# Wide third attention: stacked score products, transfers on SyncE, rotating score banks

## The edit

Before a pass, SyncE copies with 24 transfers the three query parts and the three key parts that belong together below one another, into 96 partitions of a query stack and a key stack for each group of heads. Eight more partitions hold the negative head indicators (loaded once for each of three stack buffers) and the shift (4 transfers a pass). One matmul over 96 partitions then stands for the three products of a maxima use, and one over 104 partitions for the three products and the shift of a step. The uses of banks 0 to 5, products among them (now in two halves of two banks), go through three pairs in turn; products wait only for the pair, no longer for the exponentials of the whole step before. The maxima of a pass are split into parts at once instead of tile by tile, the maxima uses are placed differently in the steps, and the late routing after the stage uses banks 6 and 7.

```diff
+        q_stack_2, key_stack_1 = under("stack_a", [4 * 512, HR * RG * K], skip=[2 * NT * ROW])
+        key_pieces_a = under("key_pieces_a", [HR * K, HR * K], skip=[2 * NT * ROW + 4 * 512 + RG * HR * K])
...
+        q_stack_0 = under("q_stack_0", [4 * 512], skip=[2 * B * HR * K])[0]
+        q_stack_1, key_stack_0 = under("stack_b", [4 * 512, RG * HR * K], skip=[6 * B * HR * K])
+        key_piece_b = under("key_piece_b", [HR * K], skip=[2 * B * HR * K + 4 * 512])[0]
+        key_piece_c = under("key_piece_c", [HR * K], skip=[6 * B * HR * K + 4 * 512 + RG * HR * K])[0]
+        q_stacks = [q_stack_0, q_stack_1, q_stack_2]
+        key_stacks = [key_stack_0, key_stack_1]
+        key_stack_2 = [key_piece_b, key_piece_c] + key_pieces_a
...
+            def q_stack(i):
+                return q_stacks[i % 3][:, :].rearrange("p (r n) -> p r n", r=RG)
+
+            def key_stack(i, r):
+                if i % 3 == 2:
+                    return key_stack_2[r][:, :]
+                return key_stacks[i % 3][:, r * HR * K:(r + 1) * HR * K]
+
+            stack_rows = [sem(f"stack_rows{n}", 16 * 24 * len(range(n, passes, 3))) for n in range(3)]
+            stack_ones = [sem(f"stack_ones{n}", 16 * RG) for n in range(3)]
+            stack_shift = sem("stack_shift", 16 * RG * passes)
...
-                parts = [[], [], []]
+                parts = [[], [], [], []]
                 if k == 0:
-                    parts[0] += pairs(i + 1, (2,))
-                    parts[1] += pairs(i + 1, (3,))
+                    parts[0] += pairs(i + 1, (3,))
+                    parts[1] += pairs(i + 1, (4,))
+                    parts[3] += pairs(i + 1, (5,))
                 if k == 1:
-                    parts[0] += pairs(i + 1, (4, 5))
-                    parts[1] += pairs(i + 1, (6,))
-                    parts[2] += pairs(i + 1, (7,))
+                    parts[0] += pairs(i + 1, (6,))
+                    parts[1] += pairs(i + 1, (7,))
+                    if i + 1 < passes:
+                        parts[3].append(("turn", i + 1))
                     if b is not None:
-                        parts[2].append(("ss", b))
+                        parts[3].append(("ss", b))
                 if k == 2:
-                    if i + 1 < passes:
-                        parts[0].append(("turn", i + 1))
+                    parts[0] += pairs(i + 2, (0,))
+                    parts[1] += pairs(i + 2, (1,))
                     if b is not None:
-                        parts[0].append(("y", b))
-                    parts[1] += pairs(i + 2, (0,))
-                    parts[2] += pairs(i + 2, (1,))
+                        parts[2].append(("y", b))
+                    parts[3] += pairs(i + 2, (2,))
...
+                return 2 * (uses.index(use) % 3)
...
+            def loaded_rows(i):
+                return stack_rows[i % 3].sem, stack_rows[i % 3].at(16 * 24 * (i // 3 + 1))
+
+            def sync(sp):
+                def keys(i):
+                    b, s = divmod(i, sets)
+                    sp.wait_ge(kb_ready.sem, kb_ready.at(2 * sets if b == 0 else 4 * sets))
+                    if i >= 3:
+                        sp.wait_ge(prod_ready.sem, prod_ready.at(6 * (i - 2)))
+                    for m, u_k in enumerate((0, 0, 1)):
+                        for r in range(RG):
+                            dims, at = slice(32 * r, 32 * r + 32), slice(32 * m, 32 * m + 32)
+                            sp.dma_start(key_stack(i, r)[at, :].bitcast(F32), kb[dims, s, u_k, b, :, :].rearrange("p h k -> p (h k)").bitcast(F32))\
+                                .then_inc(stack_rows[i % 3].sem, 16)
+
+                def queries(i):
+                    b, s = divmod(i, sets)
+                    up, low = q[s]
+                    sp.wait_ge(q_ready.sem, q_ready.at(sets * b + s + 1))
+                    for m, half in enumerate((up, low, up)):
+                        for r in range(RG):
+                            dims, at = slice(32 * r, 32 * r + 32), slice(32 * m, 32 * m + 32)
+                            sp.dma_start(q_stack(i)[at, r, :].bitcast(F32), half[dims, 512 * b:512 * b + 512].bitcast(F32))\
+                                .then_inc(stack_rows[i % 3].sem, 16)
+
+                def ones(n):
+                    for r in range(RG):
+                        sp.dma_start(key_stack(n, r)[96:96 + 2 * HR, :].bitcast(F32), minus_head[0:2 * HR, :].bitcast(F32)).then_inc(stack_ones[n].sem, 16)
+
+                def shift_rows(i):
+                    sp.wait_ge(shift_ready.sem, shift_ready.at(i + 1))
+                    for r in range(RG):
+                        sp.dma_start(q_stack(i)[96:96 + 2 * HR, r, :].bitcast(F32), shiftT[32 * r:32 * r + 2 * HR, :].bitcast(F32)).then_inc(stack_shift.sem, 16)
+
+                sp.wait_ge(constants.sem, constants.at(1))
+                ones(1)
+                for (read, n_read), load in zip(frees, (keys, queries)):
+                    sp.wait_ge(read.sem, read.at(n_read))
+                    load(0)
+                ones(0)
+                keys(1)
+                queries(1)
+                ones(2)
+                shift_rows(0)
+                for i in range(2, passes + 1):
+                    if i < passes:
+                        keys(i)
+                        queries(i)
+                    shift_rows(i - 1)
...
-                    for m, (half, u_k) in enumerate(((up, 0), (up, 1), (low, 0))):
-                        for r in (2 * h, 2 * h + 1):
-                            dims = slice(32 * r, 32 * r + 32)
-                            last = nc.tensor.matmul(PS[:, 4 + r % 2, 0:HR * K], half[dims, t * P:t * P + P], kb[dims, s, u_k, b, :, :],
-                                                    start=m == 0, stop=m == 2)
+                    j, h = divmod(p, 2)
+                    pe.wait_ge(*loaded_rows(i))
+                    for r in (2 * h, 2 * h + 1):
+                        last = nc.tensor.matmul(PS[:, bank_of(("max", u)) + r % 2, 0:HR * K], q_stack(i)[0:96, r, j * P:j * P + P],
+                                                key_stack(i, r)[0:96, :], start=True, stop=True)
                     last.then_inc(max_psum.sem, 1)
 
                 def turn(i):
-                    pe.wait_ge(rows_ready.sem, rows_ready.at(TG * (i + 1)))
+                    pe.wait_ge(rows_ready.sem, rows_ready.at(i + 1))
                     for j in range(TG):
-                        last = nc.tensor.transpose(PS[:, 4, j * P:j * P + P], max_rows[:, j, :, :].rearrange("p g c -> p (g c)"), ident)
+                        last = nc.tensor.transpose(PS[:, bank_of(("turn", i)), j * P:j * P + P], max_rows[:, j, :, :].rearrange("p g c -> p (g c)"), ident)
                     last.then_inc(turn_psum.sem, 1)
 
-                def products(n):
+                def products(n, h):
                     i, k = divmod(n, 3)
-                    b, s = divmod(i, sets)
-                    up, low = q[s]
-                    w, at, cols = WIDE[k], WIDE_AT[k], slice(512 * b, 512 * b + 512)
-                    if n:
-                        pe.wait_ge(exp_ready.sem, exp_ready.at(n))
-                    for m, (half, u_k) in enumerate(((up, 0), (up, 1), (low, 0))):
-                        for r in range(RG):
-                            dims = slice(32 * r, 32 * r + 32)
-                            nc.tensor.matmul(PS[0:w, r, :], kb[dims, s, u_k, b, :, :].rearrange("p h k -> p (h k)")[:, at:at + w], half[dims, cols],
-                                             start=m == 0, stop=False)
-                    if k == 0:
-                        pe.wait_ge(shift_ready.sem, shift_ready.at(i + 1))
-                    for r in range(RG):
-                        dims = slice(32 * r, 32 * r + 32)
-                        last = nc.tensor.matmul(PS[0:w, r, :], minus_head[dims, at:at + w], shiftT[dims, :], start=False, stop=True)
+                    w, at = WIDE[k], WIDE_AT[k]
+                    if k == 0 and h == 0:
+                        pe.wait_ge(stack_shift.sem, stack_shift.at(16 * RG * (i + 1)))
+                        pe.wait_ge(stack_ones[i % 3].sem, stack_ones[i % 3].at(16 * RG))
+                    for r in (2 * h, 2 * h + 1):
+                        last = nc.tensor.matmul(PS[0:w, bank_of(("prod", 2 * n + h)) + r % 2, :], key_stack(i, r)[0:96 + 2 * HR, at:at + w],
+                                                q_stack(i)[0:96 + 2 * HR, r, :], start=True, stop=True)
                     last.then_inc(prod_ready.sem, 1)
...
-                read, n_read = sums_read
-                pe.wait_ge(read.sem, read.at(n_read))
+                for read, n_read in frees:
+                    pe.wait_ge(read.sem, read.at(n_read))
+                lead["transpose_group"](pe, 3)
+                lead["project"](pe, 2)
                 for use in head:
+                    if use == ("max", 0):
+                        pe.wait_ge(q_ready.sem, q_ready.at(2 * sets))
                     if use == ("turn", 0):
```

(119 more changed lines are left out.)

49 lines of the change are left out of this document (21 added, 28 removed).

## The program it belongs to

```python
def _L2_xattn_ref(query, key, value, ...):
    q1 = _split_heads(query @ q1_w.T, B, Nq)
    q2 = _split_heads(query @ q2_w.T, B, Nq)
    ...
    attn1 = softmax(einsum('bhqd,bhkd->bhqk', q1, k1) * SCALE, axis=-1)
    attn2 = softmax(einsum('bhqd,bhkd->bhqk', q2, k2) * SCALE, axis=-1)
    diff_attn = attn1 - lambda_full * attn2
    x = einsum('bhqk,bhkd->bhqd', diff_attn, v1)
    ...
    x = x * rsqrt(mean(x * x, axis=-1) + EPS) * norm_w
    return x @ proj_w.T + proj_b
x = x + _L2_xattn_ref(_layernorm(x), ctx_1024, ctx_1024, ...)
```

## The kernel as it stood

| | |
|---|---|
| median of 3 runs | 1191.11 us |
| the profiled execution's own time | 1187.65 us |
| its span | 1185.8 us |
| mean granted clock of TensorE | 0.885 of full speed |
| TensorE matmuls busy | 972.9 us (82%) |
| VectorE busy | 581.3 us (49%) |
| ScalarE busy | 512.0 us (43%) |
| exponentials of the third attention | 48, from 532.4 to 707.1 us |

### One profiled run, no edit

One profiled execution on the slowest core, in us unless ns is written; L12 is line 12 of the kernel. 1 busy time (PEld: TensorE's weight loads), 2 busy tenths in 40 slices (PEclk: granted clock), 3 DMA queues, 4 the chain that ended last, 5 costly groups with the idle time before them and its releaser, 6 DMA issues. The chain is left out here.

```text
span 1185.8 us, 19765 instructions
## 1 busy us (share of the span) xinstructions
PE 972.9 (82%) x7400; PEld 781.0 (66%) x7400; DVE 581.3 (49%) x1650; ACT 512.0 (43%) x947; POOL 396.0 (33%) x372
## 2 busy tenths in 40 slices
PE   4888999999988999869888884689557886299992
PEld 3566899999977989744444443689535554288882
DVE  7875411211275333644545446245298775444443
ACT  2665644434455434323433330455345552155552
POOL 4544200000042003400000045355646557645552
PEclk9999999999997999957977675699869997599997
DMA  9999900000000000000000001666310001345543
GB/s 351 189 186 187 196 1 2 1 1 1 1 2 1 1 1 1 1 1 1 1 1 1 1 24 36 187 191 218 85 42 1 1 1 37 118 148 189 165 154 107
DMA packets 70573, 83.97 MB, mean 71 GB/s; under 512 B 5297, under 2 KB 57528, under 8 KB 70352
## 3 DMA queue, kind: packets, MB, share of 16 engines
q1 hardware_dynamic: 64336, 72.17, 25.1%
q0 software_dynamic: 4992, 8.45, 2.1%
q10 hardware_dynamic: 1152, 2.10, 0.5%
HBM read 52.34 MB, written 32.18 MB: 71 GB/s over the span
## 5 line engine op out<-in xcount | busy, mean ns | idle before, releaser
L2711 ACT ACTIVATE hT<-PS,par 128x512 f32<-128x512 f32 x200 | 136.6, 689 | 175.0 <-PE PS L2615 173.4
L2751 DVE SCALAR_TENSOR_TENSOR X<-PS,wts,X 128x128 f32<-128x128 f32 x272 | 76.5, 344 | 218.6 <-PE PS L2634 218.6
L2634 PEld LDWEIGHTS PS<-regA,hT 128*128 128x128 f32 x1024 | 119.1, 192 | 3.1 <-issue 0.5
L2634 PE MATMUL PS<-regA,hT 128*128 128x128 f32 x1024 | 119.5, 275 | 0.0
L1524 POOL TENSOR_TENSOR score<-score,mx 128x1232 f32<-128x1232 f32 x32 | 72.0, 2251 | 91.0 <-DVE mx L1395 91.0
L2382 PE MATMUL PS<-q_up,halves 128*112 128x256 f32 (+1 forms) x276 | 85.8, 311 | 8.8 <-DVE hT L2491 8.7
L1024 DVE TENSOR_REDUCE mx<-PS 128x8 f32<-128x616 f32 x64 | 51.0, 798 | 78.4 <-PE PS L908 78.0
L2613 PE MATMUL PS<-x_up,w_halves 128*128 128x512 f32 x200 | 87.0, 435 | 0.2 <-ACT hT L2711 0.2
L1117 ACT ACTIVATE hT<-PS 103x1024 f32<-103x1024 f32 (+1 forms) x48 | 47.2, 1020 | 83.0 <-PE PS L934 82.9
L2614 PE MATMUL PS<-x_low,w_halves 128*128 128x512 f32 x200 | 79.9, 400 | 0.0
L2383 PE MATMUL PS<-q_up,halves 128*112 128x256 f32 (+1 forms) x276 | 79.9, 289 | 0.0
(11 more groups left out here) (353 smaller groups left out, 2183.7 us busy)
## 6 DMA issues: line engine op xcount, KB each, us to landing
regA<-L3f_w SPq DMA_DIRECT2D x23, 704.0 KB, 4.1
regB<-L2f_w SPq DMA_DIRECT2D x23, 578.0 KB, 4.0
L2f_sorted_x<-empty_row SPq DMA_DIRECT2D x8, 1161.0 KB, 19.8
L3f_sorted_x<-empty_row SPq DMA_DIRECT2D x8, 1161.0 KB, 19.7
regA<-L0f_w SPq DMA_DIRECT2D x4, 768.0 KB, 17.0
regA<-L2f_sorted_x SPq DMA_DIRECT2D x23, 129.0 KB, 3.6
regB<-L3f_sorted_x SPq DMA_DIRECT2D x23, 129.0 KB, 4.0
par<-params SPq DMA_DIRECT2D x1, 2637.0 KB, 13.7
```

The source lines that it names most:

```text
L2634: last = nc.tensor.matmul(PS[:, 4 + n % 2, j * P:j * P + P], hT[0:rows, n % 2, k, j * P:j * P + P], w2[0:rows, e, k, :], start=k == 0, sto ...
L2711: nc.scalar.activation(hT[:, n % 2, k, :], PS[:, i % 4, :], c["act"], bias=pc(f"{tag}_b1")[:, col:col + 1]).then_inc(h_ready.sem, 1)
L2751: nc.vector.scalar_tensor_tensor(X[:, t, :], PS[:, 4 + n % 2, j * P:j * P + P], wts[:, t, e:e + 1], X[:, t, :], ALU.mult, ALU.add)\
```

## Timing with the edit

The kernel now needs 1.1% less time.

| | before | changed |
|---|---|---|
| median of 15 runs | 1189.75 us (1187.17 to 1194.62) | 1181.53 us (1166.24 to 1187.9) |
| ratio to before, 95% interval | | 0.9888 [0.9861, 0.9915] |
| profiled execution, its span | 1187.65, 1185.8 us | 1185.0, 1183.0 us |
| first and last start of the stage's 48 exponentials | 532.4, 707.1 us | 534.7, 700.4 us |
| TensorE matmuls busy, whole span | 972.9 us | 958.5 us |

The kernel became 8 us faster by the medians and 13 us by the ratio, where 38 us were forecast; measured again later it was 9 us by the ratio (0.9925). The ratio leaves out the four slowest executions, and the profiled one, 1185.0 us, is among these four. Its times also scatter over 22 us, three times as far as before.

A forecast was written before the change was run, and what follows sets the result against it. TensorE was taken to bound the stage. Products 6, maxima 27, bank rotation 6 and head 3 gave 42 us, less 4 for a lower clock: 38 us, so 1153 us, range 1130 to 1177.

The forecast's parts named there:

- idle time and clock: In the stage, rotating bank pairs take some 6 us of TensorE's roughly 20 us idle time; 4 us off for lower clock.
- a lower clock in new gaps: Deduction of 4 us from the summed gain of 42 us, for a lower granted TensorE clock.
- TensorE bounds the stage: In the changed stage TensorE ends the waits, busy 35.65 of 44, 44.76 of 50 and 50.86 of 58 us.
- Products: Score matmuls of a step, sixteen before, four over 104 rows after: some 0.25 us saved in each of 24 steps, 6 us.
- the 1.18 us that I compared with: Time taken for a step's sixteen score matmuls before the change, 614.64 to 615.82 us, at the high clock.
- Maxima: In 64 uses for the maxima six matmuls become two: 0.35 to 0.6 us each, 22 to 38 us, say 27.
- the 1.15 us of the forecast: Time taken for a whole maxima use before the change at the low clock; two matmuls should take about 0.55 us.
- Rotating banks: Three bank pairs used in turn in the stage take away some 6 us of TensorE's roughly 20 us idle time.
- The head: Before the first product, rotating pairs save some 6 us, of which the first stacks' transfers take back 3 to 4.
- all but the first should be hidden: 28 small transfers a pass, one landing after 3.4 us, hide behind passes of about 22 us with threefold stacks.
- The way to a slower kernel that I named: About 1 us per transfer in one queue: passes need 28 us instead of 22, about 1230 us; chance of slower 0.09.

## Review

### Why the forecast of 38 us was wrong

The main cause: the changed kernel makes TensorE stand idle seven times ahead of the values matmuls, six times for 2.6 to 3.0 us, because VectorE's division by the sums now comes behind both reductions of maxima of its step and no longer behind the first. That is 17.8 us of waiting for the quotient, against 4.3 before, and in an execution of 1177.4 us TensorE's clock was at the lower level behind each of the six long waits, for some 6 us behind the one looked at closely. With two useless matmuls in each of these waits the kernel took 1165.4 us instead of 1181.5, and the granted clock over the steps (from the first exponential of the stage to the last) rose from 0.77 to 0.90; with the same matmuls directly behind the values it took 1185.4 us at a clock of 0.80. With the division put one reduction earlier it took 1170.3 us. So 11 to 16 us of the expected gain were lost in a wait that the forecast did not look for.

The step that failed is the one on idle time and clock. The forecast said that bank pairs in rotation would take away 6 of TensorE's 20 us of idle time, and it set aside 4 us for a lower clock in new gaps. It counted matmuls and banks, and passed over the new order of VectorE's work, which the diff shows. What the runs showed: the rotation did take away the waits for maxima (17.3 us before, in pieces of at most 1.3 us), but the waits for the quotient took their place. TensorE's idle time over the steps did not fall, it was 22.6 us before and 26 to 28 us afterwards, and the clock stayed at the 0.76 it had before (0.74 and 0.77 in two executions). The change did not bring the low clock, which was there already, but its new waits kept the kernel there, for with them filled the clock was 0.90. The best kernel reaches 0.92.

That TensorE bounds the stage was right. On the swings of its clock, the Trainium skill describes such a case (TensorE: Matmul & The Clock Gate, "A second HAM failure mode: psum-queue depth-cycling"): a kernel whose matmul groups were parted by short idle times swung between the two clock levels. The trace agrees: 1.93 us for the values behind a wait of 2.66 us, 1.07 us behind one of 0.41.

Point by point, by the terms of the sum:

- Products, 6 us forecast: 0.92 us a step instead of 1.01 at the high clock, 1.80 instead of 1.97 at the low one, so 2 to 4 us in 24 steps. Sixteen matmuls over 32 partitions ran four side by side, so four over 104 partitions take nearly as long; the 1.18 us that I compared with was the time to the end of the last one, which overlaps the next work.
- Maxima, 27 us forecast: 0.39 us a use instead of 0.62 at the high clock, 0.51 instead of 1.07 at the low one, so 15 us for 64 uses at the high clock and 36 at the low one. The mechanism was right for one use (the 1.15 us of the forecast for a use at the low clock ran to the end of its last matmul; from start to start it was 1.07). But with the scores computed as before, no transfers and the banks in rotation, the steps took only 17 to 20 us longer, where products and maxima together were to bring 33: work on different groups of 32 partitions overlapped there. And a kernel that keeps the high clock gets less still. With the division one reduction earlier in both, the steps differed by 4 us.
- The stacks and their transfers together: the kernel without either took 1184.3 us, 3 us more than with both. With the earlier division it took 1162.3 us without stacks and 1170.3 with them, so there they cost 8 us.
- Rotating banks, 6 us forecast: much too small as the price of this part alone. With stacks but fixed banks the kernel took 1208.6 us, 27 us more than the changed one. Only 6 us of this is more idle time in the steps; the rest is clock, 0.63 instead of 0.77.
- The head, the time up to the first exponential, a net gain of 3 us forecast: a loss of 2 us against the kernel before, and 11 us against the same kernel without transfers (first exponential at 534.7 us, 532.4 before, 523.6 without). The step that failed is "all but the first should be hidden": one transfer holds SyncE 0.63 us whatever its size, the shift's four stood behind 28 others, and TensorE also waited 8 us for the second pass's stacks and 4 to 5 us for the third's. Issuing the second keys earlier brought the first exponential to 526.2 us, and 4 us of it to the end; in the kernel with the waits filled, 6 us.
- In the later passes the transfers are hidden, as forecast: with 60 of them left out, the keys of passes four to eight, the kernel took 1182.0 us. The way to a slower kernel that I named, a queue that needs longer than a pass, did not come about, but it was not far: 28 transfers need 17.6 us of a pass of 20, and with the waits for the quotient filled, at 18.7 us a pass, TensorE waited for transfers again (1.8 and 2.1 us in two passes).

In sum, of the execution of 1177.4 us: the head lost 2.5 us, the steps won 12.3 and the rest won 0.6, which makes the 10.4 us between its span and that of the kernel before. In the one profiled first, of 1185.0 us, the steps won 9.0 us and 3.9 were lost behind the stage.

With the waits filled and the second keys issued earlier the kernel took 1159.0 us, 31 us under the kernel before. So the two faults together account for most of what was missing; that the result then comes near the forecast is in part luck, since the clock of 0.89 in its steps was no term of the sum and the gain of the products and maxima was set too high.

Better than both is the rotation without stacks, with the division one reduction earlier and one spare matmul ahead of the values in seven steps: 1148.1 us, a ratio of 0.965 to the kernel before.

What stays open: which of the waits in the kernel before hold its clock at 0.76, as none of them in the steps is longer than 1.3 us; how much of a gain in the stage is lost behind it, where the time from the last exponential to the end was 476 to 485 us in the profiled executions; and how much of the scatter of the changed kernel (22 us) is the chance of where its clock falls. Its executions of 1166 us had a granted clock of 0.90, those of 1186 us of 0.88.

### What to carry to other kernels

Where several engines hand work round, read in the diff the new order of the operations on each engine, not only what is added or removed, and ask which wait of the limiting engine each operation ends. In a stage in which TensorE's granted clock lies between its two levels, look at how long its matmuls take behind each wait. Here seven waits, 17.8 us in all, cost another 16 us, which came back when they were filled; so shorten such a wait, or try a few spare matmuls in it, before rebuilding the matmuls themselves. Price small transfers by what each costs the engine that issues it, and put the one that the critical chain waits for ahead of those that fill later buffers.

### What the runs showed of the hardware

- Idle time and clock: fourteen useless float32 matmuls of 128x512 in waits of 2.6 us made the kernel 16 us faster. The same ones behind the values took 21 us of TensorE's time there and made it 4 us slower.
- A transfer between parts of SBUF issued by SyncE took 0.62 to 0.67 us of its queue at 64, 38.5 and 16 KB alike.
- Products and maxima on different groups of 32 partitions ran at the same time though they belong to different uses (606.60 and 607.01 us in the kernel without stacks). Stacking 104 partitions for one matmul took a step from 1.01 to 0.92 us at the high clock, and from 1.97 to 1.80 at the low one.
